# Part of VectorE's work moved to ScalarE, GpSimd, TensorE and PSUM operands, with a new order of the head loop, in an eight-core linear-attention and mixture-of-experts kernel

## What was changed

What VectorE did with operands in SBUF alone goes elsewhere or gets an operand in PSUM. The cast of the next head's weights (w_top) is ScalarE's. For the softplus, ScalarE writes 1 + e into PSUM bank A[0] (f_w), and VectorE makes one instruction out of it where it had two; GpSimd's next step subtracts where it added. The column sums' additions of epsilon go to GpSimd (columns). The diagonal of q k comes from four 128x128 matmuls that VectorE multiplies by the identity, where GpSimd multiplied q and k and TensorE summed by a vector of ones. In the solve one copy becomes a product with a PSUM operand. In the output's norm q's own norm is folded into epsilon, which takes one small instruction off VectorE and one off GpSimd for each head, and two more off GpSimd in columns. Squares are written over their PSUM source. Last, all engines' orders in the head loop are new.

The functions (cut):

```diff
@@ -501,7 +498,7 @@
 
                 pool.wait_ge(f_relu, half(n, s))
                 pool.wait_ge(f_sub, half(n, s))
-                nc.gpsimd.tensor_tensor(fsp[:, s, 3], fsp[:, s, 3], fsp[:, s, 0], ALU.add).then_inc(f_add, 1)
+                nc.gpsimd.tensor_tensor(fsp[:, s, 3], fsp[:, s, 0], fsp[:, s, 3], ALU.subtract).then_inc(f_add, 1)
 
             @of_head(0)
             def softplus_b(n, s):
...
@@ -510,27 +507,21 @@
                 nc.gpsimd.tensor_tensor(fsp[:, s, 3], fsp[:, s, 3], fsp[:, s, 2], ALU.add).then_inc(f_sum, 1)
 
             @of_head(0)
-            def q_times_k(n):
-
-                pool.wait_ge(silu_done, cv(n, CQ))
-                pool.wait_ge(f_sum, half(n, F))
-                nc.gpsimd.tensor_tensor(fsp[:, F, 2].rearrange("p (b n) -> p b n", b=C), qd[:], kd[:, F], ALU.mult).then_inc(qk_prod, 1)
-
-            @of_head(0)
             def columns(n):
 
+                pool.wait_ge(sq_done, TURNED * (n + 1))
+                wait(pool, ms_done, n - 2)
+                nc.gpsimd.tensor_scalar(nsum[:], sqs[:, 1:3], EPS_L2, -1.0, ALU.add, ALU.mult)
+                nc.gpsimd.tensor_scalar(qcol[:, n % 3], sqs[:, 0], EPS_L2, 4.0 * DK * EPS_NORM, ALU.add, ALU.mult)
+                nc.gpsimd.tensor_scalar(ssum[:], sqs[:, 1:3], EPS_L2, None, ALU.add).then_inc(sums_read, 1)
                 pool.wait_ge(sums_read, n + 1)
-                nc.gpsimd.tensor_tensor(sinv[:], ssum[:], mhalf[:, 0:3 * C].rearrange("p (x b) -> p x b", x=3), ALU.pow
+                nc.gpsimd.tensor_tensor(sinv[:], ssum[:], mhalf[:, 0:HALVES * C].rearrange("p (x b) -> p x b", x=HALVES), ALU.pow
                                         ).then_inc(inv_done, 1)
                 pool.wait_ge(inv_done, n + 1)
-                nc.gpsimd.tensor_tensor(sinv2[:], sinv[:, 1:], sinv[:, 1:], ALU.mult).then_inc(inv2_done, 1)
+                nc.gpsimd.tensor_tensor(sinv2[:], sinv[:], sinv[:], ALU.mult).then_inc(inv2_done, 1)
 
                 wait(pool, r_init, half(n - 1, F))
-                nc.gpsimd.tensor_tensor(nk[:], nsum[:], sinv[:, 1:], ALU.mult)
-
-                wait(pool, ms_done, n - 2)
-                nc.gpsimd.tensor_tensor(qcol[:, n % 3, 1], sinv[:, 0], sinv[:, 0], ALU.mult)
-                nc.gpsimd.tensor_copy(qcol[:, n % 3, 0], sinv[:, 0])
+                nc.gpsimd.tensor_tensor(nk[:], nsum[:], sinv[:], ALU.mult)
 
                 for s in (L, F):
                     wait(pool, tt_copied[s], hi(n - 2, LEVELS - 1))
...
@@ -576,20 +567,16 @@
             @of_head(0)
             def inv_rms(o):
 
-                pool.wait_ge(ms_eps, o + 1)
+                pool.wait_ge(ms_done, o + 1)
 
                 wait(pool, acc_done, 2 * o)
-                nc.gpsimd.tensor_tensor(rr[:, 1], rr[:, 0], mhalf[:, 0:C], ALU.pow).then_inc(ms_pow, 1)
-                pool.wait_ge(ms_pow, o + 1)
-                nc.gpsimd.tensor_tensor(rr[:, 2], rr[:, 1], qcol[:, o % 3, 0], ALU.mult).then_inc(r_ready, 1)
+                nc.gpsimd.tensor_tensor(rr[:, 1], rr[:, 0], mhalf[:, 0:C], ALU.pow).then_inc(r_ready, 1)
 
...
@@ -689,6 +675,17 @@
             nc.scalar.mul(gb2h, gb2h, 0.5).then_inc(s_act, 1)
             act.wait_ge(s_act, 3)
 
+            @of_head(0)
+            def w_top(m):
+
+                act.wait_ge(w_loaded, 16 * (m + 1))
+
+                wait(act, proj_done, cv(m - 2, CQ))
+                wait(act, g_proj, m - 1)
+                nc.scalar.copy(whh[:, m % 2], wh[:]).then_inc(w_high, 1)
+
+            w_top(0)
+
             def betas():
...
@@ -733,12 +730,12 @@
             def squares(n, x):
 
                 act.wait_ge(turned, TURNED * n + x + 1)
-                wait(act, sq_done, TURNED * n + x)
 
                 wait(act, sums_read, n)
                 at = (QF, KL, KF).index(x)
                 for b in range(C):
-                    ins = nc.scalar.activation(sq[:, b], quad(A[TURNED_BANK[x]])[:, b], ACT.Square, accum_out=sqs[:, at, b:b + 1])
+                    square = quad(A[TURNED_BANK[x]])[:, b]
+                    ins = nc.scalar.activation(square, square, ACT.Square, accum_out=sqs[:, at, b:b + 1])
                 ins.then_inc(sq_done, 1)
 
             @of_head(0)
...
@@ -755,11 +752,18 @@
                 nc.scalar.activation(fsp[:, s, 1], fsp[:, s, 1], ACT.Exp, scale=-1.0).then_inc(f_exp, 1)
 
             @of_head(0)
+            def f_w(n, s):
+                act.wait_ge(f_exp, half(n, s))
+                if s == L:
+                    act.wait_ge(gate_done, n + 1)
+                else:
+                    act.wait_ge(f_sub, half(n, L))
+                nc.scalar.activation(A[0][:], fsp[:, s, 1], ACT.Identity, bias=1.0).then_inc(f_w1, 1)
+
+            @of_head(0)
             def f_l(n, s):
                 act.wait_ge(f_exp, half(n, s))
 
-                if s == F:
-                    wait(act, sums_done, n)
...
@@ -940,21 +947,10 @@
 
         @block.vector
         def _(dve):
-            @of_head(0)
-            def w_top(m):
-
-                dve.wait_ge(w_loaded, 16 * (m + 1))
-
-                wait(dve, proj_done, cv(m - 2, CQ))
-                wait(dve, g_proj, m - 1)
-                nc.vector.tensor_copy(whh[:, m % 2], wh[:]).then_inc(w_high, 1)
-
 
             for s in (L, F):
                 dve.wait_ge(s_x[s], 16)
                 nc.vector.tensor_copy(xh[:, s], xT[:, s]).then_inc(s_xs, 1)
-                if s == L:
-                    w_top(0)
                 dve.wait_ge(s_xs, 2 * s + 1)
                 nc.vector.tensor_tensor(xl[:, s], xT[:, s], xh[:, s].bitcast(FP), ALU.subtract).then_inc(s_xs, 1)
                 dve.wait_ge(s_xfm, s + 1)
...
@@ -989,31 +985,16 @@
             @of_head(0)
             def f_low(n, s):
 
-                dve.wait_ge(f_exp, half(n, s))
+                dve.wait_ge(f_w1, half(n, s))
                 wait(dve, d_done, half(n - 1, s))
-                nc.vector.tensor_scalar(fsp[:, s, 3], fsp[:, s, 1], 1.0, 1.0, ALU.add, ALU.subtract).then_inc(f_w1, 1)
-                dve.wait_ge(f_w1, half(n, s))
-                nc.vector.tensor_tensor(fsp[:, s, 3], fsp[:, s, 1], fsp[:, s, 3], ALU.subtract).then_inc(f_sub, 1)
-
-            @of_head(0)
-            def sums(n):
-                dve.wait_ge(sq_done, TURNED * (n + 1))
-
-                wait(dve, col_done, n)
-                nc.vector.tensor_scalar(nsum[:], sqs[:, 1:3], EPS_L2, -1.0, ALU.add, ALU.mult)
-                nc.vector.tensor_scalar(ssum[:, 1:3], sqs[:, 1:3], EPS_L2, None, ALU.add)
-                nc.vector.tensor_scalar(ssum[:, 0], sqs[:, 0], EPS_L2, 4.0 * DK, ALU.add, ALU.mult)
-                dve.wait_ge(sums_done, n + 1)
-                nc.vector.tensor_copy(qk[:], qk_ps).then_inc(sums_read, 1)
+                nc.vector.scalar_tensor_tensor(fsp[:, s, 3], A[0][:], 1.0, fsp[:, s, 1], ALU.subtract, ALU.subtract).then_inc(f_sub, 1)
 
             @of_head(0)
             def init_at(n):
 
-
                 wait(dve, o_mm, n - 2)
-                dve.wait_ge(sums_read, n + 1)
-                nc.vector.tensor_tensor(AT[:, n % 3], bcast(ident[:].unsqueeze(1), [P, C, P]),
-                                        bcast(qk[:].unsqueeze(2), [P, C, P]), ALU.mult).then_inc(at_init, 1)
+                dve.wait_ge(diag_mm, n + 1)
+                nc.vector.tensor_tensor(AT[:, n % 3], quad(A[2]), bcast(ident[:].unsqueeze(1), [P, C, P]), ALU.mult).then_inc(at_init, 1)
 
             @of_head(0)
             def init_r(n, s):
...
@@ -1111,12 +1092,13 @@
                 step(nc.vector.tensor_tensor(bM[:, 0:BN * BN].rearrange("q (j i) -> q j i", i=BN),
                                              bW[:, 0:BN * BN].rearrange("q (j i) -> q j i", i=BN),
                                              bcast(bnb[:].unsqueeze(1), [NB, BN, BN]), ALU.mult))
+                y = bY[:, 0:BN].rearrange("q (p j l) -> q p j l", j=2, l=2)
+                nc.vector.tensor_tensor(y[:, :, 1], block_pairs(bW, 2)[:, :, BN + 2:BN + 4],
+                                        bnb[:].rearrange("q (p i) -> q p i", i=4)[:, :, 2:4], ALU.mult)
                 step(nc.vector.tensor_copy(block_pairs(bS, 1)[:, :, 1], block_pairs(bM, 1)[:, :, 1]))
                 S2, M2 = block_pairs(bS, 2), block_pairs(bM, 2)
                 first = bW[:, 0:BN // 2].rearrange("q (p l) -> q p l", l=2)
                 step(nc.vector.tensor_tensor(first, M2[:, :, BN + 2:BN + 4], bcast(S2[:, :, 1:2], [NB, BN // 4, 2]), ALU.mult))
-                y = bY[:, 0:BN].rearrange("q (p j l) -> q p j l", j=2, l=2)
-                nc.vector.tensor_copy(y[:, :, 1], M2[:, :, BN + 2:BN + 4])
                 step(nc.vector.tensor_tensor(y[:, :, 0], first, M2[:, :, 2:4], ALU.add))
                 second = bW[:, BN // 2:BN].rearrange("q (p j) -> q p j", j=2)
                 nc.vector.tensor_copy(S2[:, :, 2:BN + 3:BN], y[:, :, :, 0])
...
@@ -1196,10 +1178,7 @@
             def mean_square(o):
                 dve.wait_ge(osum_mm, o + 1)
                 wait(dve, r_ready, o)
```

(119 more changed lines are left out.)

211 lines of the change are left out of this document (90 added, 121 removed).

## The computation

```python
def attention(x):                       # H = 16 heads, Dk = Dv = 128
    q, k, v = (silu(causal_conv4(x @ w)) for w in (q_w, k_w, v_w))
    gk = -exp(A_log) * softplus(x @ f_w1 @ f_w2 + dt_bias)
    beta = sigmoid(x @ b_w)
    q = q * rsqrt(sum(q * q) + 1e-6) * Dk ** -0.5
    k = k * rsqrt(sum(k * k) + 1e-6)
    for t in range(T):                  # for each head, S is 128x128
        S = S * exp(gk[t])[:, None]
        S = S + beta[t] * outer(k[t], v[t] - k[t] @ S)
        o[t] = q[t] @ S
    gate = x @ g_w1 @ g_w2 + g_b2
    o = o * rsqrt(mean(o * o) + 1e-5) * o_norm_w * sigmoid(gate)
    return o.reshape(T, H * 128) @ o_w
x = layernorm(x + attention(x))
x = layernorm(x + experts(x))           # top 2 of 16 experts, and a shared one
```

## Baseline

| what | value |
|---|---|
| median of 3 runs | 1104.68 us (1101.0 to 1111.73) |
| profiled execution, its own time | 1106.46 us |
| its span, slowest core (all eight) | 1104.8 us (1083.9 to 1104.8) |
| mean granted TensorE clock of that core | 0.914 |
| busy in the span: TensorE, VectorE, ScalarE, GpSimd | 958.1, 782.8, 518.0, 736.5 us |
| chain that ended last, by engine | PE 64%, DVE 18%, DMA 7%, issue 6%, ACT 2%, POOL 2% |
| one 128x128 by 128x128 matmul in float32 (ch) | 328 ns on the mean, 256 of them |
| ScalarE, a 128x1024 activation out of PSUM (pre) | 973 ns on the mean, with one other form |

### One profiled run, no edit

How to read it: one execution, slowest core, us unless ns; L and a number is a source line. 1 busy time by engine, 2 the same in 40 slices (tenths; PEclk the granted TensorE clock), 3 DMA queues, 4 the chain that set the end, 5 groups by cost and what they waited for, 6 DMA issues and landing times.

```text
span 1104.8 us, 19750 instructions; the slowest of 8 cores (1083.9 to 1104.8 us)
## 1 busy us (share of the span) xinstructions
PE 958.1 (87%) x6572; PEld 865.4 (78%) x6572; DVE 782.8 (71%) x1677; ACT 518.0 (47%) x1175; POOL 736.5 (67%) x997
## 2 busy tenths in 40 slices
PE   5577789989999999999999898989898988877995
PEld 3366778878888888888888887979797978765884
DVE  4466486848687878787878677878677775413898
ACT  0764364636464646464646364646463641112331
POOL 3398486857777777777777677878776776212241
PEclk8887898989899999999999899999898999766998
DMA  4102212131212021313121312120303021410100
GB/s 131 46 2 55 29 28 58 24 66 23 67 23 68 23 68 23 68 23 68 23 67 23 68 23 68 23 68 22 68 22 50 22 49 23 162 43 1 58 30 19
DMA packets 128739, 50.45 MB, mean 46 GB/s; under 512 B 69760, under 2 KB 124032, under 8 KB 128640
## 3 DMA queue, kind: packets, MB, share of 16 engines
q1 hardware_dynamic: 128640, 49.20, 18.9%
HBM read 37.06 MB, written 12.12 MB: 45 GB/s over the span
## 4 chain that ended last, share of the span: by engine, by line
PE 64%; DVE 18%; DMA 7%; issue 6%; ACT 2%; POOL 2%; SPq 0%; another core or an unknown queue 0%; POOLq 0%; DVEq 0%; ACTq 0%
PE a L1463 17%; PE ch L1463 11%; PE tiL L1463 8%; PE lvF L1463 8%; PE lvL L1463 6%; PE tiF L1463 6%; DVE pre L987 3%; DMA blk<-scr_A 2%; PE a L1549 2%; DMA scr_nb<-nb 2%; DVE bY L1119 2%; PE a L1570 2%; DMA scr_A<-NTK 1%; DVE ssum L1004 1%; PE tiL L1627 1%
## 5 line engine op out<-in xcount | busy, mean ns | idle before, releaser
L607 POOL TENSOR_TENSOR NTK<-NTK,PB 128x256 f32<-128x256 f32 x192 | 131.5, 685 | 127.7 <-issue 106.9
L987 DVE SCALAR_TENSOR_TENSOR pre<-a,const,pre 128x1023 f32<-128x1023 f32 (+1 forms) x144 | 157.8, 1096 | 10.2 <-ACT pre L709 9.8
L828 ACT COPY U<-ch 128x128 f32<-128x128 f32 x128 | 33.9, 265 | 234.6 <-PE ch L1463 231.4
L1463 PE MATMUL lvF<-FF,NTK 128*128 128x128 f32 (+3 forms) x896 | 133.5, 296 | 5.8 <-POOL FF L610 4.1
L1463 PEld LDWEIGHTS lvF<-FF,NTK 128*128 128x128 f32 (+3 forms) x896 | 120.9, 193 | 8.3 <-POOL FF L610 4.9
L610 POOL TENSOR_TENSOR FF<-FF,PB 128x512 f32<-128x512 f32 x96 | 109.9, 1145 | 0.0
L1463 PE MATMUL lvL<-FL,NTK 128*128 128x64 f32 (+3 forms) x896 | 104.2, 259 | 2.1 <-POOL FL L610 2.0
L1463 PEld LDWEIGHTS lvL<-FL,NTK 128*128 128x128 f32 (+3 forms) x896 | 100.2, 179 | 4.6 <-POOL FL L610 2.7
L1463 PE MATMUL a<-xh,whh 128*128 128x512 f32 (+1 forms) x192 | 78.8, 411 | 8.9 <-DVE pre L987 8.9
L1463 PE MATMUL ch<-R,TT 128*128 128x128 f32 x256 | 62.3, 328 | 21.6 <-DVE R L1170 21.0
L709 ACT ACTIVATE pre<-a,const 128x1024 f32<-128x1024 f32 (+1 forms) x48 | 46.7, 973 | 62.0 <-PE a L1463 61.9
(11 more groups left out here) (326 smaller groups left out, 2870.9 us busy)
## 6 DMA issues: line engine op xcount, KB each, us to landing
wh<-in_heads SPq DMA_DIRECT2D x16, 512.0 KB, 6.5
scr_A<-NTK SPq DMA_DIRECT2D x32, 256.0 KB, 2.7
TM<-scr_T SPq DMA_DIRECT2D x16, 512.0 KB, 3.9
TT<-scr_TT SPq DMA_DIRECT2D x16, 512.0 KB, 4.9
fsp<-in_experts SPq DMA_DIRECT2D x6, 384.0 KB, 3.4
ow<-in_o_w SPq DMA_DIRECT2D x16, 128.0 KB, 4.9
wh<-in_experts SPq DMA_DIRECT2D x3, 384.0 KB, 4.0
R<-in_xT SPq DMA_DIRECT2D x2, 512.0 KB, 8.2
```

The source lines that it names most:

```text
L607: nc.gpsimd.tensor_tensor(kl, kl, bcast(pl[:, :, 1:2], [P, C * HALF // n, n]), ALU.mult)
L828: nc.scalar.copy(U[:, g // C, g % C], u_ps).then_inc(u_done, 1)
L987: nc.vector.scalar_tensor_tensor(dst, src, w, dst, ALU.mult, ALU.add).then_inc(conv_done if back == HALO else conv_step, 1)
L1463: return nc.tensor.matmul(o, l, r, start=start, stop=stop)
```

## Forecast, written ahead of the run

TensorE, busy 49.99 of 54.00 us a turn, was taken as near its limit. Idle 2.6 us plus half of 1.5 us clock, less 0.6, gave about 2.7 us a turn, 43 over 16: 1104.7 to 1062 us, range 1030 to 1102.

## Measured

Faster: a run takes 3.6% less time than it did.

The kernel after took 1073.36 us (median of 10 runs, 1061.09 to 1084.65) against 1111.68 us for the kernel before in the same comparison. The ratio is 0.964, with a 95% interval of 0.960 to 0.969: 3.6% faster, where the forecast was 1062 of 1104.7, or 3.9%.

The account below looks back on a forecast made before the run.

Parts of the forecast that it names:

- the small VectorE instructions on the chain: Head loop, solve and column sums: longest chain pieces, a 1.72 us copy and 1.23 us epsilon addition, are removed or moved.
- the diagonal's matmuls as a cost: TensorE in the head loop: four matmuls of about 0.33 us replace short ones, costing some 0.6 us a turn.
- idle time expected back: TensorE in the head loop: of 4.0 us idle a turn, 2.6 us was expected to be won.
- expected from the clock: After the solve's gap: granted clock 0.79 for 8.1 us; closing the gap returns half of 1.5 us a turn.
- The start and the end of the kernel: Outside the head loop: prologue and experts were to stay as they were.
- the other outcome: Head loop: new waiting 4 us a turn beyond what is won gives 1129 us; slower by over 1% had chance 0.10.
- room around the scan: VectorE off the chain: losing the cast, softplus passes and the rest, some 7 us a turn, makes room there.
- The feared chain: End of a turn: F half's levels 4 to 6 chain through TensorE, VectorE and GpSimd beside the scan; 4 us a turn.

## Afterwards

### Why the prediction was right in the sum and wrong in what it was made of

**The main cause.** The largest part of the gain came with two edits that the prediction put down as a cost or did not price: the diagonal of q k by four matmuls on TensorE, which GpSimd had multiplied, and q's norm folded into the output's. With only these two in the old kernel and its old order (and the squares written over their source), the time was 0.978 of before (0.969 to 0.986), 2.2 of the 3.6%. The folded norm alone gave 0.990, so the diagonal gives about another 1.2% by difference. On the mean of eight cores TensorE was idle 4.0 us a turn in place of 4.6 and busy 49.9 us in place of 50.7, at a granted clock of 0.97 in place of 0.96.

Why these two gain is in part argued. Before, GpSimd waited some 3.4 us a turn for q (44.5 us in 13 turns) with the next head's products standing behind in its fixed order, and its power over 12 columns took 2.8 us ahead of the column factors. From the last square on ScalarE to VectorE's first product by these factors it was 8.0 us before, 7.1 with the folded norm and 5.8 with the diagonal too (medians on core 7); where the sums alone had moved to GpSimd, 8.9, and that kernel took 1.018. But with the diagonal, the norm and the sums on GpSimd it was 6.8 us, with VectorE still waiting 1.5 us for the factors, and the time was 0.977: this path isn't the whole of it. TensorE's own wait at the end of the turn fell from 1.8 to 1.4 us. Which of the edits that come with the diagonal gains most wasn't separated.

**The step that failed: the small VectorE instructions on the chain.** The prediction read two long small instructions on the chain of waits, the solve's copy of 1.72 us and the sums' addition of 1.23 us, and took most of the 2.6 us a turn of idle time from removing them. The copy alone gave 0.5% (0.995, 0.991 to 1.000); its 1.72 us was the longest of 16 executions, with a median of 1.25 us on that core and 0.54 us on core 7. The sums' move to GpSimd gave nothing beside the diagonal (0.977 with it, 0.978 without): VectorE had 1.9 us less to do and waited 1.5 us for the factors in its place. Without the diagonal it cost 2.3% by difference; the factors then came 1.0 us later after the last square, and VectorE waited 4.0 us for them in place of 1.7. A length on the chain of one turn is not what its removal gives.

**The step that failed with it: the diagonal's matmuls as a cost.** They were put down as 0.6 us a turn against, and what they take off the other engines as nothing. TensorE spent 12.4 us in 13 turns on the old sums by a vector of ones and 13.7 us on the new matmuls, 0.1 us a turn more. Groups of core 7, 180 to 900 us, of the kernel before and then of the one after:

```profile
L1463 PE MATMUL a<-ones,fsp 128*128 128x1 f32 x104 | 12.4, 240 | 0.0
```

```profile
L1438 PE MATMUL a<-qd,kd 128*128 128x128 f32 x104 | 13.7, 275 | 0.0
```

With what it took off the other engines the term had the wrong sign: about 1.2% of gain by difference.

**The idle time and the clock.** Of 2.6 us a turn of idle time expected back, 1.0 came (4.9 to 3.9 us on core 7). TensorE's largest wait, 1.8 us a turn for the column sums, did go, but its waits in the scan grew from 33 to 39 us in 13 turns, and 0.8 us a turn of waiting for GpSimd is new. The busy time fell by 1.0 us, although the work grew by 0.1, where 0.75 us had been expected from the clock. The granted clock over the loop rose from 0.97 to 0.98 on that core and from about 0.965 to 0.9875 on the mean of cores 4 to 7, which by itself would make 1.2 us of 50.5. So the clock gave back somewhat more than was forecast. That it did because gaps were closed fits the traces but isn't shown: no run changed the gaps alone.

Net, 2.7 us a turn were forecast and 2.1 measured on core 7 (29 us over 14 turns). The start and the end of the kernel were said to stay. Ahead of the first output it was 1.6 us less on core 7 and 5.5 us less on the mean of cores 4 to 7, but that stretch holds three turns of the loop; behind the last output it was 3.7 and 4.3 us less. The total was right because the errors met: 1.6 us too much idle time against too little from the clock, too high a cost of the matmuls and a shorter end. That is luck in the sum. The prediction's price for the other outcome has a slip as well: 4 us of new waiting beyond what is won would be 64 us over 16 turns and not 24.

**The cast and VectorE's load.** The prediction called the load off the chain "room around the scan" and gave it no price. Moving the cast of 1.39 us a turn to ScalarE alone gave 1.003 (0.999 to 1.006): no gain, as it stood. VectorE lost 7 us of 43 in the whole change, as forecast; the sum of an engine that isn't the limit doesn't say what is gained. ScalarE was to take 2 to 3 us a turn more. It took over 2.2 us, but its total fell from 30.0 to 29.4 us, as its new order needs one load of activation tables of 1.28 us less in a turn (64 loads before and 51 after in 720 us).

**The order.** All changed instructions but the softplus in the old order took 0.981, the new kernel with the old softplus 0.971, the new kernel 0.964. So the order is worth about 1% and the softplus about 0.7%, each near the edge of what these runs resolve. The old instructions in the new order took 1.114: in that order GpSimd's power for the columns stands ahead of a level that TensorE needs, and it waited some 8 us a turn for VectorE, while TensorE waited 3.9 us a turn for GpSimd's product of q and k. Instructions and order are one change here. The feared chain, levels 4 to 6 of half F at the end of a turn, is there (1.81 us of softplus and 0.97 and 1.67 us of powers on GpSimd in front of level 5, with TensorE idle for 1.9 us of 10.25), but it costs less than what was won.

**Short instructions on VectorE.** Most of the copy's length wasn't work: the same 64 x 8 elements took 163 to 1725 ns from SBUF to SBUF on core 7 (418 to 1722 on core 2), and its neighbours of that shape with an operand in PSUM 148 to 161 ns. The Trainium skill, "SBUF — State Buffer", section "Who interferes with whom", states that VectorE's copies and tensor_scalar in a two-port mode take a pair of SBUF ports that GpSimd shares, and that the loser of this exclusive lock is blocked for the whole instruction. The trace agrees: the copy with both ends in SBUF varied by 1.3 us on core 2, and two neighbours with an end in PSUM by 2 ns or less. Whether the copy ran in that mode, and which GpSimd instruction held it up, isn't shown.

**What stays open.** Why moving the sums alone to GpSimd cost 2.3% isn't explained in full: the factors came 1.0 us later, and the mean turn was 1.5 us longer, or 2.1 us longer than with the copy alone. The diagonal alone, without the folded norm, wasn't run, nor was the new place of the squares without the diagonal. The gains and losses of about 1% and less (diagonal, order, softplus, copy) are estimates by difference.

### What to carry to other kernels

Before pricing a change by the chain of waits, look at every engine that works a fixed list in order, and ask which instruction there waits for a late operand while work that needs nothing stands behind it: the edits that moved that one instruction away, at 0.1 us of cost on the busiest engine, gave more (about 1.2%) than shortening the long pieces that the chain showed (0.5% and nothing). Don't count an instruction as removed when it moves to an engine that comes late to it in its own order; the same move cost 2.3% in one setting and nothing in another. When the order of an engine's list changes, count its table loads again. And test the parts of a bundled change one by one: the sum of the forecast can be right while two of its terms have the wrong size or sign.

### What the runs showed of the hardware that I had not expected

A power on GpSimd goes by its columns: 2.3 us at the shortest and 2.8 in the median for 128x12, 1.66 us for 128x8, 1.0 us for 128x4 and 0.55 us for 128x1, where a product of 128x8 takes 0.20 us. With the folded norm alone the same 128x8 took 2.17 us in the median and 1.63 at the shortest. By its shortest, median and longest ns, in the kernel before (core 7) and in the new one (core 5):

```profile
L523 POOL TENSOR_TENSOR sinv<-ssum,mhalf x16: 2281/2806/2822, 58.3 to 882.9; 128x12 f32<-128x12 f32 x16
```

```profile
L518 POOL TENSOR_TENSOR sinv<-ssum,mhalf x16: 1657/1664/1675, 54.4 to 842.8; 128x8 f32<-128x8 f32 x16
```

And turns of the same loop differ by several us within one core (a tenth under 54.2 us and a mean of 55.8 before, 52.9 and 54.3 after), so one turn is not enough to price a change; the one that was priced, of 54.0 us, was among the shortest. What lengthens a turn isn't shown: the wait for the blocks' DMA round trip, 4.6 us in the window on core 6 and 28.9 on core 5 before, doesn't go with the turns' mean (56.2 and 55.5 us).
